# Two-layer graph attention: opening stages re-ordered, second-kind products moved from GpSimd to VectorE

## The edit

In the table stage GpSimd does nothing any more. VectorE makes the products of both kinds for all eight groups, one group ahead (products), and both low halves with their denominator columns; ScalarE only rounds the high halves, both now with the same scale. The positive products have two buffers in place of one.
In the chunk stage the chunks are unrolled; a transpose of the s2 column, broadcast, replaces the matmul that spread s2 from the transposed x, and runs three chunks behind; the transposed x has four buffers; the first adjacency tile and part of the constants are loaded by the sync queue; the maximum of |h| is taken chunk by chunk.
The exponentials of the columns no longer wait for the edges and codes of tile 0 nor for the row exponents, which come behind the first products. The mean of h is summed on TensorE from h itself by 64 matmuls, in place of one from the sum of x. TensorE starts tile 1 behind group 5 in place of ahead of group 4. The branch y_neg of ScalarE is not used, as neg_on_dve holds all eight groups.

```diff
-        xT_sb = scratch[:, :, 0:XC]
+        xT_sb = scratch[:, :, :].rearrange("p a f -> p (a f)").rearrange("p (s f) -> p s f", f=XC)
+        XBUFS = 4
...
-        slot_pos = scratch[:, 0, :]
-        slot_neg = [under_masks[:, n * GJ * D:(n + 1) * GJ * D] for n in range(early)] + [
-            (scratch[:, 1, :], acc[:, :, :].rearrange("p b c -> p (b c)")[:, 0:GJ * D])[n % 2]
+        slots_pos = [scratch[:, n % 2, :] for n in range(NG)]
+        low_wts = wts_pos[:, :, :].rearrange("p t c -> p (t c)").bitcast(F32)
+        slots_neg = [under_masks[:, n * GJ * D:(n + 1) * GJ * D] for n in range(early)] + [
+            (low_wts[:, 0:GJ * D], acc[:, :, :].rearrange("p b c -> p (b c)")[:, 0:GJ * D])[n % 2]
             for n in range(early, NG)]
+        neg_on_dve = tuple(range(NG))
...
-        def low_half(wts, slot, g):
-            denominator_columns(nc.vector, wts, 0, g)
+        def low_half(wts, vkind, slot, g):
+            denominator_columns(nc.vector, wts, vkind, g)
             return nc.vector.scalar_tensor_tensor(
                 wts[:, GJ * g:GJ * (g + 1), HALF:HALF + D], wts[:, GJ * g:GJ * (g + 1), 0:D], -LO,
...
-            for k in range(XSLOTS):
-                if k == 2:
-                    sp.wait_ge(const_in, 16 * CONSTS)
-                sp.dma_start(x_in[:, k].rearrange("p (k e) d -> p k (e d)", e=2), x_chunks[k]).then_inc(x_in_landed[k], 16)
-            with sp.Fori(1, CHUNKS // XSLOTS) as u:
-                for k in range(XSLOTS):
-                    sp.wait_ge(xT_done, XSLOTS * u - XSLOTS + k + 1)
-                    sp.dma_start(x_in[:, k].rearrange("p (k e) d -> p k (e d)", e=2),
-                                 x_chunks[ds(XSLOTS * u + k, 1)].rearrange(
-                        "o p k f -> p (o k) f")).then_inc(x_in_landed[k], 16)
+            def load_x(c):
+                if c >= XSLOTS:
+                    sp.wait_ge(xT_done, c - XSLOTS + 1)
+                sp.dma_start(x_in[:, c % XSLOTS].rearrange("p (k e) d -> p k (e d)", e=2), x_chunks[c]).then_inc(
+                    x_in_landed[c % XSLOTS], 16)
+            load_x(0)
+            sp.dma_start(h_rhs[:, 0:D], w0t).then_inc(const_in, 16)
+            sp.dma_start(ba_sb[:, :], ba.to_broadcast([P, 1])).then_inc(const_in, 16)
+            load_x(1)
+            sp.dma_start(b0_row[:, :], b0.to_broadcast([P, D])).then_inc(const_in, 16)
+            for c in range(2, CHUNKS):
+                load_x(c)
+                if c % 3 == 2 and c // 3 < QUARTERS:
+                    q = c // 3
+                    sp.dma_start(adj_in[:, q, :], adj_v[0, 0, :, q, :]).then_inc(adj_landed[q], 16)
+            for dst, src in ((w1_sb[:, :], w1), (b1_row[:, :], b1.to_broadcast([P, D])),
+                             (wdst_row[:, :], watt[:, D:2 * D].to_broadcast([P, D]))):
+                sp.dma_start(dst, src).then_inc(later_in, 16)
...
-            def copy_xT(c, b, first=False):
+            def copy_xT(c):
                 act.wait_ge(xT_done, c + 1)
-                if not first:
-                    act.wait_ge(s2_done, c - 1)
-                nc.scalar.activation(xT_sb[:, b, :], xT_ps[b], ACT.Identity,
-                                     accum_out=chunk_stats[:, 1, ds(c, 1)]).then_inc(xT_copied, 1)
-            def copy_s2(c, b):
+                if c >= XBUFS:
+                    act.wait_ge(h_done, c - XBUFS + 1)
+                nc.scalar.copy(xT_sb[:, c % XBUFS, :], xT_ps[c % 2]).then_inc(xT_copied, 1)
+            def copy_s2(c):
                 act.wait_ge(s2_done, c + 1)
-                nc.scalar.copy(s2_row[:, ds(c * XC, XC)].rearrange("p (k i e) -> p k e i", k=XT // 2, e=2),
-                               s2_ps[b].rearrange("p (k e i) -> p k e i", k=XT // 2, e=2)).then_inc(s2_copied, 1)
+                nc.scalar.copy(s2_row[:, c * XC:(c + 1) * XC].rearrange("p (k i e) -> p k e i", k=XT // 2, e=2),
+                               s2_ps[c % 2].rearrange("p (k e i) -> p k e i", k=XT // 2, e=2)).then_inc(s2_copied, 1)
...
-            copy_xT(0, 0, first=True)
-            copy_xT(1, 1, first=True)
-            copy_s2(0, 0)
-            for q in range(QUARTERS):
-                first, last = max(1, q * CHUNKS // 8), (q + 1) * CHUNKS // 8
-                if first < last:
-                    with act.Fori(first, last) as u:
-                        for b in range(2):
-                            copy_xT(2 * u + b, b)
-                            copy_s2(2 * u + b - 1, 1 - b)
-                act.dma_start(adj_in[:, q, :], adj_v[0, 0, :, q, :]).then_inc(adj_landed[q], 16)
-                if q:
-                    make_present(q - 1, 0)
-            copy_s2(CHUNKS - 1, 1)
-            make_present(QUARTERS - 1, 0)
-            act.wait_ge(h_added, 2)
+            for c in range(CHUNKS):
+                copy_xT(c)
+                if c >= 4:
+                    copy_s2(c - 4)
+                if c % 3 == 0 and c >= 6:
+                    make_present(c // 3 - 2, 0)
+            for c in range(CHUNKS - 4, CHUNKS):
+                copy_s2(c)
+                if c == CHUNKS - 4:
+                    act.wait_ge(s2_copied, 3 * CHUNKS // QUARTERS)
+                    make_signs(2, 0)
+            nc.scalar.activation(veps[:, :], sig_bias[:, 0:1], ACT.Exp)
+            act.wait_ge(bias_ready, 1)
+            nc.scalar.activation(v[:, 0, :], s12[:, :, 1], ACT.Exp, bias=cst[:, 3:4])
+            nc.scalar.activation(v[:, 1, :], s12[:, :, 1], ACT.Exp, bias=cst[:, 4:5], scale=SLOPE).then_inc(exp_out, 1)
             act.wait_ge(s2_copied, CHUNKS)
-            make_signs(2, 0)
             make_signs(3, 0)
...
-            nc.scalar.activation(beta[:, :], zlow[:, :], ACT.Exp).then_inc(exp_out, 1)
...
             def hi_halves(n):
                 g = NG - 1 - n
                 act.wait_ge(y_pos, n + 1)
-                act.wait_ge(y_neg, n + 1)
-                high_half(wts_neg, slot_neg[n], g, 1.0).then_inc(hi_neg, 1)
-                high_half(wts_pos, slot_pos, g, 1.0 / LO).then_inc(hi_pos, 1)
-            def lo_half(n):
-                act.wait_ge(left_neg, n + 1)
-                low_from_left_over(wts_neg, slot_neg[n], NG - 1 - n).then_inc(lo_neg, 1)
+                if n == NG - 1:
+                    act.wait_ge(lo_neg, NG - 1)
+                high_half(wts_pos, slots_pos[n], g, 1.0 / LO).then_inc(hi_pos, 1)
+                if n in neg_on_dve:
+                    act.wait_ge(y_neg_dve, neg_on_dve.index(n) + 1)
+                act.wait_ge(h_summed, n + 1)
+                high_half(wts_neg, slots_neg[n], g, 1.0 / LO).then_inc(hi_neg, 1)
...
             for n in range(NG):
+                if n not in neg_on_dve:
+                    y_neg(n)
                 hi_halves(n)
-                if n:
-                    lo_half(n - 1)
+                if n == 0:
+                    act.wait_ge(rows_in, 1)
+                    nc.scalar.activation(alpha[:, :], zM[:, :], ACT.Exp)
+                    nc.scalar.activation(beta[:, :], zlow[:, :], ACT.Exp).then_inc(rows_out, 1)
                 for make, q, tile in flags_beside[n]:
                     make(q, tile)
-            lo_half(NG - 1)
+            make_signs(3, 3)
             make_present(3, 3)
-            make_signs(3, 3)
+            act.wait_ge(rows_out, 1)
...
-            def take_h(c, b):
+            nc.vector.memset(ones[:, :], 1.0).then_inc(h_rhs_ready, 1)
+            def take_h(c):
                 dve.wait_ge(h_done, c + 1)
                 nc.vector.tensor_copy(
-                    s12[:, ds(c * XT, XT), :].rearrange("p (n k) c -> p n k c", n=2), h_ps(b)[:, :, :, D:D + 2])
+                    s12[:, c * XT:(c + 1) * XT, :].rearrange("p (n k) c -> p n k c", n=2),
+                    h_ps(c % 2)[:, :, :, D:D + 2]).then_inc(s12_made, 1)
                 nc.vector.tensor_tensor(
-                    h_all[:, ds(c * XT, XT), :].rearrange("p (n k) d -> p n k d", n=2), h_ps(b)[:, :, :, 0:D],
+                    h_all[:, c * XT:(c + 1) * XT, :].rearrange("p (n k) d -> p n k d", n=2), h_ps(c % 2)[:, :, :, 0:D],
                     b0_row[:, :].unsqueeze(1).unsqueeze(1).to_broadcast([P, 2, 2, D]), ALU.add).then_inc(h_out, 1)
+            def thresholds(first, last):
+                nc.vector.tensor_scalar(neg_thr[:, first:last], s12[:, first:last, 0], cst[:, 9:10], None, ALU.add)
+                nc.vector.tensor_scalar(thr[:, first:last], s12[:, first:last, 0], cst[:, 9:10], -1.0,
+                                        ALU.add, ALU.mult).then_inc(h_added, 1)
...
                                                ALU.logical_shift_right, ALU.bitwise_or).then_inc(codes_made, 1)
-            TQ = TILES // QUARTERS
-            for q in range(QUARTERS):
-                with dve.Fori(q * CHUNKS // 8, (q + 1) * CHUNKS // 8) as u:
-                    for b in range(2):
-                        take_h(2 * u + b, b)
-                dve.wait_ge(h_out, (q + 1) * CHUNKS // 4)
```

(226 more changed lines are left out.)

28 lines of the change are left out of this document (5 added, 23 removed).

## The computation

```python
# x: 8192 x 128 float32, adj: 8192 x 8192 int32 (about 0.4% ones, symmetric, with the diagonal)
def layer0(x, adj, W, b_W, a_vec, b_a):
    h = x @ W.T + b_W
    e = (h @ a1)[:, None] + (h @ a2)[None, :] + b_a[0]
    e = where(e > 0, e, 0.2 * e)                 # LeakyReLU
    return softmax(where(adj > 0, e, -9e15), axis=1) @ h
def layer1(X, A, W_fc, b_fc, w_att, b_att):      # no LeakyReLU
    H = X @ W_fc + b_fc
    s = (H @ w_att[:d])[:, None] + (H @ w_att[d:])[None, :] + b_att
    return softmax(where(A > 0, s, -1e9), axis=1) @ H
x = layernorm(x + layer0(x, adj, ...))
x = layernorm(x + layer1(x, adj, ...))
```

## Baseline

| | |
|---|---|
| time, median of 3 runs | 1560.6 us (1560.04 to 1562.14) |
| profiled execution: time / span | 1561.15 us / 1559.4 us |
| busy in the span: PE, DVE, ACT, POOL | 92%, 79%, 57%, 20% |
| chunk stage: last h of the 16 chunks taken by DVE | 52.4 us from the start |
| first product of the table stage on DVE starts | 68.48 us |
| last low half on DVE ends | 142.5 us |
| last group's matmuls of tile 0 end, unpacking for tile 2 starts | 148.6 us |
| DVE busy 70 to 80 / 80 to 90 / 90 to 100 us | 9.97 / 10.00 / 7.76 us |
| PE busy 220 to 420 us, granted clock, DMA share | 200.0 us, 1.00, 1.03 |
| branch compare on DVE (L622, 128x4096) at 45.3, 71.5, 103.6, 131.3 us | 2.35, 4.00, 3.87, 4.18 us |
| unpack of 8 mask parts on DVE (L742) at 79.6, 114.4, 148.6 us | 8.07, 2.76, 2.77 us |
| GpSimd busy 70 to 80 / 110 to 120 us | 10.00 / 2.22 us |
| longest wait of PE in 150 to 260 us (for ScalarE's copy of x1T) | 12.0 us |

### Its profile

How to read it: one execution, slowest core, us unless ns; L and a number is a source line. 1 busy time by engine, 2 the same in 40 slices (tenths; PEclk the granted TensorE clock), 3 DMA queues, 4 the chain that set the end, 5 groups by cost and what they waited for, 6 DMA issues and landing times.

```text
span 1559.4 us, 36173 instructions
## 1 busy us (share of the span) xinstructions
PE 1442.0 (92%) x12712; PEld 1256.5 (81%) x12712; DVE 1226.0 (79%) x2757; ACT 889.4 (57%) x734; POOL 313.3 (20%) x360
## 2 busy tenths in 40 slices
PE   7337699999999999999999999994899999999998
PEld 5226588888888888888888888883788888888887
DVE  3797788898888898989888889855776666666665
ACT  4677888888888888988888888811200000000000
POOL 0253222221221221222122122211311010110101
PEclk9758899999999999999999999996999999999999
DMA  5456999999999999999999999915121211111110
GB/s 167 176 177 206 306 339 334 327 366 338 340 344 341 314 365 329 347 333 351 348 334 345 343 324 358 295 36 148 38 61 52 59 52 57 53 55 57 54 57 24
DMA packets 173876, 348.89 MB, mean 224 GB/s; under 512 B 78752, under 2 KB 124704, under 8 KB 141088
## 3 DMA queue, kind: packets, MB, share of 16 engines
q1 hardware_dynamic: 171840, 343.98, 67.7%
q10 hardware_dynamic: 2016, 4.66, 0.9%
HBM read 302.45 MB, written 29.36 MB: 213 GB/s over the span
## 4 chain that ended last, share of the span: by engine, by line
PE 89%; DVE 5%; issue 2%; ACT 2%; DMA 1%; POOL 1%; ACTq 0%; DVEq 0%; POOLq 0%
PE psum L1047 55%; PE psum L1135 28%; PE psum L1020 1%; DVE masks L742 1%; PE psum L1062 1%; PE psum L1026 1%; PE psum L1125 1%; DVE edges L622 1%; DMA adj_in<-in_adj 1%; DVE scratch L247 1%; ACT present L459 0%; ACT edges L467 0%; PE psum L1085 0%; PE psum L1056 0%; DVE wts_pos L263 0%
## 5 line engine op out<-in xcount | busy, mean ns | idle before, releaser
L1047 PE MATMUL psum<-wts_neg,masks 128*128 128x258 f16 x3968 | 881.7, 273 | 1.3 <-DVE masks L742 1.3
L1047 PE MATMUL psum<-wts_pos,masks 128*128 128x258 f16 x3968 | 881.6, 273 | 0.0
L459 ACT ACTIVATE present<-adj_in,sig_bias 128x2048 fp8e3<-128x2048 int32 x256 | 503.8, 1991 | 1.9 <-DMA adj_in<-in_adj 1.8
L1135 PE MATMUL psum<-wts_pos,masks 128*128 128x258 f16 x3968 | 443.7, 273 | 0.0
L1135 PEld LDWEIGHTS psum<-wts_pos,masks 128*128 128x128 fp8e4 x3968 | 386.9, 97 | 56.6
L1047 PEld LDWEIGHTS psum<-wts_neg,masks 128*128 128x128 fp8e4 x3968 | 385.9, 97 | 52.5 <-issue 1.5
L1047 PEld LDWEIGHTS psum<-wts_pos,masks 128*128 128x128 fp8e4 x3968 | 386.9, 98 | 49.8
L953 POOL TENSOR_TENSOR veps<-mv,eps 128x1 f32<-128x1 f32 x128 | 149.4, 1167 | 1096.5 <-DVE mv L789 1096.5
L742 DVE TENSOR_SCALAR masks<-words 128x1024 uint16<-128x1024 uint16 x768 | 276.3, 430 | 110.3 <-PE psum L1135 48.0
L467 ACT ACTIVATE edges<-s_row,neg_thr 128x2048 int8<-128x2048 f32 x128 | 255.1, 1994 | 62.6 <-DVE codes L653 62.6
L586 ACT COPY acc<-psum 128x258 f32<-128x258 f32 x64 | 24.0, 375 | 422.8 <-PE psum L1135 420.4
(11 more groups left out here) (125 smaller groups left out, 876.5 us busy)
## 6 DMA issues: line engine op xcount, KB each, us to landing
adj_in<-in_adj SPq DMA_DIRECT2D x252, 1024.0 KB, 6.6
words_dram<-words SPq DMA_DIRECT2D x64, 256.0 KB, 5.7
present<-words_dram SPq DMA_DIRECT2D x64, 256.0 KB, 2.6
xh_dram<-scratch SPq DMA_DIRECT2D x64, 128.0 KB, 5.9
masks<-in_x SPq DMA_DIRECT2D x16, 256.0 KB, 3.2
adj_in<-in_adj ACTq DMA_DIRECT2D x4, 1024.0 KB, 4.8
x_res<-in_x SPq DMA_DIRECT2D x64, 64.0 KB, 5.2
adj_in<-xh_dram SPq DMA_DIRECT2D x8, 512.0 KB, 7.1
```

The costliest lines, as they stand in the source:

```text
L459: nc.scalar.activation(present[:, q, :].bitcast(FLAG), adj_in[:, q, :], ACT.Sigmoid, bias=sig_bias[:, 0:1], scale=64.0, saturate=False).th ...
L1047: last = nc.tensor.matmul(acc_ps[b][kind][:, 0:COLS], stationary(masks[:, b, kind], j), wts[:, j, :], start=(n == 0), stop=(n == TILES - 1))
L1135: last = nc.tensor.matmul(acc_ps[b][0][:, 0:COLS], stationary(mask1(t, b), j), wts_pos[:, j, :], start=(j == 0), stop=(j == TILES - 1))
```

## Forecast, written ahead of the run

VectorE was taken to bound the table stage, with TensorE gapless behind the opening. 18 us from the setup plus 2 to 4 from the table stage minus 2 was written as 19 to 20 us, giving 1541 us, range 1532 to 1554.

## On the chip

The kernel now needs 1.7% less time.

The changed kernel takes 1533.98 us (median of 4 runs, 1532.66 to 1534.68) against 1560.52 us before (1560.04 to 1562.14): 26.5 us less, a ratio of 0.9827 with a 95% interval of 0.981 to 0.9844. The profiled executions differ by more, 1559.4 to 1530.5 us of span: the profiled one of the changed kernel was its fastest (1532.66 us), that of the kernel before (1561.15 us) lay above its median.

The account below looks back on a forecast made before the run.

Parts of the forecast that it names:

- TensorE busy without a gap behind the opening, so the gain arrives whole: Behind the first 150 us: TensorE is busy 200 of 200 us, so the opening's gains should reach the end nearly whole.
- The wait of 12 us for the copy of x1T: Behind the opening: this wait of 12 us was expected to stay, only shifted in time.
- First product 18 us earlier: Chunk stage and setup: the first product was to start at 50 us instead of 68.5, 18 us earlier.
- The chunk stage: Before the first product: cheaper s2 spread saves some 7 us; earlier constants and lost accumulator reads 1 to 3 more.
- Edges, codes and row exponents (3.2 and 1.3 us) counted as gained: Setup: the first product no longer stands behind edges, codes and row exponents, about 3.2 and 1.3 us.
- Table stage 2 to 4 us shorter: Weight-table stage: VectorE's 74 us come out at 68 to 75, counted as 2 to 4 us in the sum.
- The stretch: Table stage: VectorE's instructions lengthened while GpSimd works, about 25 us, which goes with GpSimd's work.
- The added work: Table stage: VectorE takes over eight products and eight low halves with their columns, 21 us more.
- 2 us back for tile 1's matmuls in one go: Behind group 5: TensorE's five groups of tile 1 arrears, 80 matmuls together, may take back 2 us.
- The way to a slower kernel, 16 answers of ScalarE at 1.6 us each: Table stage: VectorE waits for ScalarE behind its flags, 26 us, giving about 1567 us; chance of slower 0.05.

## Looking back

### Why the prediction was right, and where it was off

**The main cause.** The kernel is 26.5 us faster for two reasons in its first 150 us. First, VectorE, the bound of the stage that makes the weight tables, no longer works beside GpSimd: before, its instructions there were longer by 25.0 us than by themselves (eight unpackings 8.07 instead of 2.76 us, products up to 2.96 instead of 1.22), and it waited 6.7 us for ScalarE. Both are 0 after. It pays 18.8 us for the work taken over. With that work alone given back to GpSimd and ScalarE the kernel took 1544.0 us, 10.0 more; with 12 useless GpSimd operations beside the changed stage it took 1558.9 us, 24.9 more, and VectorE lost 25.0. Second, that stage starts at 48.2 instead of 68.5 us, of which 5.5 us are work that has only moved into the stage. Undone one by one, the transposes that spread s2 are worth 5.0 us and the later place of edges, codes and row exponents 2.1 us. With the 10.0 us that is 17.1 of the 26.5 us, if the parts add up. The other 9.4 us no run has undone; the profiles put them mostly ahead of the first product, in about 3 us of the chunk stage and 5.5 us of waits and small instructions behind it.

**TensorE busy without a gap behind the opening, so the gain arrives whole: right.** The unpacking for tile 2 starts 29.5 us earlier, and the span of the profiled executions is 28.9 us shorter. TensorE was busy in all of 780 us behind the opening (180 to 960 us), with a granted clock of 1.00. The wait of 12 us for the copy of x1T stayed, as forecast (12.3 us).

**First product 18 us earlier: nearly right, 20.3.** The chunk stage gives 7.5 us (8 to 10 forecast), and the time between the last h and the first product fell from 16.1 to 3.4 us. Putting the spread of s2 back to a matmul alone cost 5.0 us, not 7. The forecast took TensorE's saved busy time for saved time: it saves 6.9 us of work, but waits 2.2 us more for VectorE and ScalarE. Of the 12.7 us behind the last h, 7.2 come back when the old order of the setup is put back. The other 5.5 us (not the moved work, which is among the 7.2) fit three things read from the profiles: the wait for the signs of tile 0 was 5.08 us before and 2.02 with the old order put back alone; the last maximum of |h| is over one chunk and takes 0.69 us, where it was over a quarter of the nodes and took 2.28; and an edges instruction, 1.14 us to the next start, now stands among the chunks.

**Edges, codes and row exponents (3.2 and 1.3 us) counted as gained: the mechanism was wrong.** They are moved behind the first product, on VectorE, which is full there, so they cost the same. With the old order put back alone, the first product came 7.2 us later and the table stage was 5.5 us shorter, and the kernel took 1536.1 us, only 2.1 more. The forecast counted this work as gone and never added it to the table stage.

**Table stage 2 to 4 us shorter: the mechanism right, the size too small.** It went from 73.9 to 65.4 us, 8.5 less, and the last low half ended at 113.7 us, ahead of the 118 to 127 forecast. The stretch was forecast as 25 us and measured as 25.0. The added work was forecast as 21 us, from durations (1.23 us and 1.21 with 0.2), and measured as 18.8, since from one start to the next it is 1.14 and 1.21 us. Left out were the 6.7 us of waits that go (more gain), and 5.5 us of moved-in work (less gain): 25.0 + 6.7 - 18.8 - 5.5 is 7.4, near the measured 8.5. The two omissions nearly cancel, and that is luck. Of the missing 1.1 us some 0.7 go, by the profiles, with the second buffer for products: before, six products started 1.25 us after the low half in front of them, now none waits for it, and the step is 1.14 us. The waits were no gain by themselves: in the kernel with the work back on GpSimd, 5.3 us of them could be brought back and the time stayed (1544.0 and 1543.8 us), for the stretch fell by 4.8.

**2 us back for tile 1's matmuls in one go: they did hold up the end, yet the time behind the last low half did not grow.** From the last low half to the unpacking for tile 2 it took 6.2 us before and 5.5 after. TensorE had not caught up: from 99.88 us it ran 176 matmuls without a gap, the 80 of tile 1's arrears among them, so that the last group's started at 117.0 us, though its tables had been ready at 113.7. Without the arrears ahead of them the unpacking could have come up to 3.3 us earlier, an estimate from these two times. What the forecast had left out is that the old end was slow too. There the last but one group's matmuls waited for ScalarE's low half of the second kind until 141.12 us, TensorE standing for 9.37 us before them, and the first 19 of them went at 0.22 us each and not at 0.11, at a granted clock of 0.50.

```profile
99.88 0.37 PE L1108 MATMUL psum<-wts_neg,masks 128*128 128x258 f16 x1 [3.88 <-DVE wts_neg L266]
```

This row is of the changed kernel; the next is of the kernel before.

```profile
141.12 0.38 PE L1085 MATMUL psum<-wts_neg,masks 128*128 128x258 f16 x1 [9.37 <-ACT wts_neg L272]
```

**The way to a slower kernel, 16 answers of ScalarE at 1.6 us each: it did not come.** VectorE waits for ScalarE nowhere in the stage. That is not due to products made one group ahead: without that the kernel took 1533.9 us and had no such wait either. The second product (1.14 us) covers the first one's rounding (1.04 to 1.06 us).

Together: 20.3 and 8.5 and 0.7 make the 29.5 us of the opening, where 18 and 2 to 4 less 2 were forecast. These add up to 18 to 20 us, not to the 19 to 20 written. So the opening gained some 10 us more than forecast, 2.3 of them in the start, about 5.5 in the table stage and 2.7 behind it. The medians differ by 26.5 us, some 2 us less than the profiled executions, of which the changed kernel's was its fastest; against the 1541 us forecast, 1534.0 were measured, within the range of 1532 to 1554.

### What to carry to other kernels

Before work is spread over GpSimd to relieve a full VectorE, price GpSimd's time as VectorE's time: here 12 operations of 2.07 us cost VectorE 25.0 us. It was cheaper for VectorE to do 18.8 us of work itself than to have GpSimd do it beside it, by 10.0 us of the kernel's time. Compare the duration of the same instruction in a place where GpSimd stands still; the difference shows in no wait of the profile. And work moved from ahead of a stage to behind its start is worth nothing if the same engine bounds that stage: add it where it lands (here 5.5 us, and 2.1 us of real gain for a first product 7.2 us earlier).

### What the runs showed of the hardware

VectorE and GpSimd took turns here: beside 12 GpSimd operations, 2.07 us each by themselves, 12 instructions of VectorE were longer by about 2.1 us each, whatever their own length (0.20 to 2.35 us), and GpSimd's took 3.24 us. A run of short instructions suffers most: eight unpackings of 0.35 us each lasted 11.69 us beside GpSimd operations of 0.45 to 2.29 us that followed on one another without a gap, 8.9 us more for 2.76 us of work. In two kernels with the second kind on GpSimd the loss did not depend on how VectorE's work was ordered: waits for ScalarE took as much off the stretch as they added (28.0 + 0 and 23.2 + 5.3 us, 1544.0 and 1543.8 us).
